# Zero matmuls ahead of the first load, and another order of the work in the last attention step

## The edit

Nine matmuls of a zeroed 128x128 piece of the (still unused) `probs_xg` buffer run on TensorE ahead of its wait for the first weights; VectorE zeroes the piece first. In the last attention step TensorE's work is put in another order: `rank_candidates`, transposes of normalised rows, `list_blocks` and router logits now stand between attention tiles, and between the passes of the last tile. The first gathered block is turned (`turn(0, 0)`) ahead of the logits of tile 2, and those waits for the expert weights stand later. ScalarE's copies for the same step are reordered to match. The arithmetic is the same.

```diff
@@ -57,6 +57,7 @@
 PEELED = 14
 SPLIT_FROM = (0, 4, 6, 9)
 W2_SPLIT_FROM = PEELED - 1
+WARMING = 9
 assert KN == NB == 4 and T == 4 and KF == 2 and COLS == P and BLOCKS % GATHERS == 3 and (BLOCKS - 1 - PEELED) % GATHERS == 0
 
 
@@ -235,6 +236,7 @@
         xn_stored = [sem(f"xn_stored{h}") for h in range(2)]
         weights_stored, last_weights_stored, pads_stored = sem("weights_stored"), sem("last_weights_stored"), sem("pads_stored")
 
+        warm_ready = sem("warm_ready")
         const_pool, const_ready, zeros_ready, gate_ready = sem("const_pool"), sem("const_ready"), sem("zeros_ready"), sem("gate_ready")
 
         q_done, k_done, kT_ready = sem("q_done"), sem("k_done"), sem("kT_ready")
@@ -412,6 +414,7 @@
 
             base = [0]
 
+            nc.vector.memset(probs_xg[:, 0:P], 0.0).then_inc(warm_ready, 1)
             dve.wait_ge(const_pool, 5)
             then(nc.vector.tensor_scalar(col_e_i[:], col_p_i[:], 4, None, ALU.logical_shift_right))
             then(nc.vector.tensor_scalar(col_lb_i[:], col_p_i[:], LB - 1, None, ALU.bitwise_and))
@@ -869,10 +872,10 @@
                     normalise(b - 1, 2, False)
                     normalise(b - 1, 3, False)
                 if last:
+                    shift_rows(b, 0)
                     evacuate_xnT(b - 1, 2, 0)
+                    turn(0, 0)
                     evacuate_xnT(b - 1, 3, 1)
-                    shift_rows(b, 0)
-                    turn(0, 0)
                     shift_rows(b, 1)
                     router_exp(b - 1)
                     return
@@ -1196,23 +1199,32 @@
                 nc.tensor.matmul(ps_blk[:, lo:hi], col_e[:], sel[:, lo:hi], start=True, stop=True).then_inc(slots_done, 1)
 
             def attend(b, t, last=False):
+                attend_start(b, t, last)
+                for n in range(3):
+                    attend_pass(b, t, n, last)
+
+            def attend_start(b, t, last):
 
                 pe.wait_ge(xT_hi_ready, T * b + t + 1)
                 if last:
                     pe.wait_ge(x2_ready, T * (b - 1) + min(t + 2, T))
                 elif t >= 2:
                     pe.wait_ge(exp_done, T * (b + 1) + t)
-                for n, (x_part, p_part) in enumerate(((xT_hi, probsT_hi), (xT_lo, probsT_hi), (xT_hi, probsT_lo))):
-                    if n == 1:
-                        pe.wait_ge(xT_lo_ready, T * b + t + 1)
-                    for k in range(KN):
-                        if t == 0 and n == 0:
-                            pe.wait_ge(pt_hi_ready, KN * b + k + 1)
-                        elif t == 0 and n == 2:
-                            pe.wait_ge(pt_lo_ready, KN * b + k + 1)
-                        mm = nc.tensor.matmul((ps_av_last if last else ps_av)[t][:], x_part[:, k, t * P:(t + 1) * P], p_part[:, k, :],
-                                              start=(n == 0 and k == 0), stop=(n == 2 and k == KN - 1))
-                mm.then_inc(av_done, 1)
+
+            def attend_pass(b, t, n, last):
+
+                x_part, p_part = ((xT_hi, probsT_hi), (xT_lo, probsT_hi), (xT_hi, probsT_lo))[n]
+                if n == 1:
+                    pe.wait_ge(xT_lo_ready, T * b + t + 1)
+                for k in range(KN):
+                    if t == 0 and n == 0:
+                        pe.wait_ge(pt_hi_ready, KN * b + k + 1)
+                    elif t == 0 and n == 2:
+                        pe.wait_ge(pt_lo_ready, KN * b + k + 1)
+                    mm = nc.tensor.matmul((ps_av_last if last else ps_av)[t][:], x_part[:, k, t * P:(t + 1) * P], p_part[:, k, :],
+                                          start=(n == 0 and k == 0), stop=(n == 2 and k == KN - 1))
+                if n == 2:
+                    mm.then_inc(av_done, 1)
 
             def turn(j, buf):
 
@@ -1261,28 +1273,35 @@
             def last_step(b):
 
                 attend(b, 1, True)
+                rank_candidates(0)
+                transpose_xn(b - 1, 0, 0)
                 attend(b, 2, True)
-                rank_candidates(0)
-                for t in range(2):
-                    transpose_xn(b - 1, t, t)
                 list_blocks(0)
-                attend(b, 3, True)
+                transpose_xn(b - 1, 1, 1)
+                attend_start(b, 3, True)
+                attend_pass(b, 3, 0, True)
                 pe.wait_ge(slots_ready, 1)
-                for t in range(2):
-                    logits(b - 1, t)
-                for t in range(2, T):
-                    transpose_xn(b - 1, t, t - 2)
+                logits(b - 1, 0)
+                attend_pass(b, 3, 1, True)
+                transpose_xn(b - 1, 2, 0)
+                logits(b - 1, 1)
+                attend_pass(b, 3, 2, True)
 
                 expert = expert_of(0)
+                pe.wait_ge(xnT_ready, T * (b - 1) + 3)
+                turn(0, 0)
+                logits(b - 1, 2)
+                transpose_xn(b - 1, 3, 1)
                 for k in range(1, KN):
                     pe.wait_ge(w13_loaded[k], 16)
                 pe.wait_ge(w13_lo_ready, 2)
                 pe.wait_ge(w2_loaded, 16 * 3)
-                logits(b - 1, 2)
-                turn(0, 0)
                 logits(b - 1, 3)
                 return expert
 
+            pe.wait_ge(warm_ready, 1)
+            for i in range(WARMING):
+                nc.tensor.matmul(ps_table, probs_xg[:, 0:P], probs_xg[:, 0:P], start=True, stop=True)
             pe.wait_ge(wqk_loaded, 16)
             project(0, 0)
             project(0, 1)
```

## What the kernel has to compute

```python
def _L0_xattn_ref(teacher_logits, teacher_features, Wq, bq, Wk, bk):
    query = jnp.einsum('bnc,dc->bnd', teacher_features, Wq) + bq
    key = jnp.einsum('bnc,dc->bnd', teacher_features, Wk) + bk
    attention = jax.nn.softmax(jnp.einsum('bnd,bmd->bnm', query, key), axis=-1)
    return jnp.einsum('bln,bmn->blm', teacher_logits, attention)

def _L0_ffn_ref(hidden_states, Wg, W1, W2, W3, bias):
    x = hidden_states.reshape(-1, 512)
    routing_weights = jax.nn.sigmoid(x @ Wg.T)
    _, top_k_index = jax.lax.top_k(routing_weights + bias, 2)
    top_k_weights = jnp.take_along_axis(routing_weights, top_k_index, axis=1)
    top_k_weights = top_k_weights / top_k_weights.sum(axis=-1, keepdims=True)
    one_hot = jax.nn.one_hot(top_k_index, 8)
    expert_w = jnp.einsum('tk,tke->te', top_k_weights, one_hot)
    h1, h3 = jnp.einsum('th,efh->tef', x, W1), jnp.einsum('th,efh->tef', x, W3)
    g = jax.nn.silu(h1) * h3 * expert_w[:, :, None]
    return jnp.einsum('tef,ehf->th', g, W2)

x = x + jnp.tanh(g_xattn[0]) * _L0_xattn_ref(_layernorm(x), ctx_1024, Wq, bq, Wk, bk)
x = x + jnp.tanh(g_ffn[0]) * _L0_ffn_ref(_layernorm(x), Wg, W1, W2, W3, bias)
```

## The kernel as it stood

| what | before |
|---|---|
| time, median of 3 runs (lowest to highest) | 377.68 us (375.32 to 380.17) |
| span of the profiled execution | 373.7 us |
| that execution's own time | not recorded apart from the three runs; its span is the number to set its rows against |
| PE busy | 330.9 us (89%) |
| POOL busy | 198.6 us (53%) |
| share of the chain that ended last: DMA, PE, DVE | 40%, 23%, 13% |
| of that, scatters with addition (`out<-plain_ops,scatter_tok`) | 34% |
| gather of one block, issue to landing (median of 39) | 3.5 us |

### One profiled run, no edit

How to read it: one execution, slowest core, us unless ns; L and a number is a source line. 1 busy time by engine, 2 the same in 40 slices (tenths; PEclk the granted TensorE clock), 3 DMA queues, 4 the chain that set the end, 5 groups by cost and what they waited for, 6 DMA issues and landing times.

```text
span 373.7 us, 6150 instructions
## 1 busy us (share of the span) xinstructions
PE 330.9 (89%) x1566; PEld 237.0 (63%) x1567; DVE 188.5 (50%) x485; ACT 149.3 (40%) x266; POOL 198.6 (53%) x288
## 2 busy tenths in 40 slices
PE   4689999798999999999999989998999989999800
PEld 1255768575867745667767767776776767677500
DVE  2377647967695558754894283333333323333200
ACT  2665663554343445653824422322322232233100
POOL 1735851763543734866674665555554655555231
PEclk9999999897899689999999999999999999999975
DMA  6999378149707450554536445455456545554332
GB/s 208 386 407 430 120 231 332 57 119 357 311 0 265 135 169 23 122 85 89 93 78 116 84 89 90 87 107 93 88 102 106 91 89 110 95 95 93 56 56 28
DMA packets 21762, 53.16 MB, mean 142 GB/s; under 512 B 3728, under 2 KB 3760, under 8 KB 20848
## 3 DMA queue, kind: packets, MB, share of 16 engines
q0 software_dynamic: 8800, 20.64, 30.0%
q1 hardware_dynamic: 12944, 32.31, 23.6%
HBM read 33.74 MB, written 19.21 MB: 142 GB/s over the span
## 4 chain that ended last, share of the span: by engine, by line
DMA 40%; PE 23%; DVE 13%; issue 11%; POOL 5%; ACT 3%; POOLq 1%; SPq 1%; DVEq 1%; ACTq 0%
DMA out<-plain_ops,scatter_tok 34%; PE ps_e L1317 6%; PE ps_a L1213 4%; DMA rows_sb<-x_rows 3%; PE ps_e L1213 2%; DMA xT_sb<-x_cols 2%; PE ps_e L1131 2%; PE ps_e L1142 2%; PE ps_a L1337 2%; DVE hots L549 2%; DVE split_ops L445 1%; POOL scatter_tok L1070 1%; DMA probs_xg<-xn_dram,gather_tok 1%; PE ps_t L1221 1%; POOL probs_xg L1065 1%
## 5 line engine op out<-in xcount | busy, mean ns | idle before, releaser
L1076 POOL DMA_INDIRECT out<-plain_ops,scatter_tok x39 | 65.1, 1669 | 67.9 <-DMA out<-plain_ops,scatter_tok 45.2
L669 DVE SCALAR_TENSOR_TENSOR plain_ops<-plain_ops,probs_xg,ps_e 128x256 f32<-128x256 f32 x39 | 18.7, 480 | 83.0 <-ACT plain_ops L920 79.7
L1065 POOL DMA_INDIRECT probs_xg<-xn_dram,gather_tok x39 | 42.2, 1081 | 30.8 <-POOL gather_tok L1062 30.8
L926 ACT COPY plain_ops<-ps_a 128x512 f32<-128x512 f32 x39 | 22.9, 587 | 80.2 <-DMA out<-plain_ops,scatter_tok 65.6
L1317 PE MATMUL ps_e<-w,split_ops 128*128 x137 | 38.4, 396 | 0.0
L920 ACT ACTIVATE plain_ops<-ps_e 128x256 f32<-128x256 f32 x39 | 14.9, 383 | 56.3 <-PE ps_e L1317 56.3
L1317 PE MATMUL ps_e<-w_hi,split_ops 128*128 x78 | 36.9, 481 | 0.0
L1317 PE MATMUL ps_e<-split_ops 128*128 x136 | 35.2, 337 | 0.0
L1213 PE MATMUL ps_a<-split_ops 128*128 128x512 f32 x96 | 31.5, 469 | 2.7 <-ACT split_ops L791 2.4
L1062 POOL COPY gather_tok<-slot_tok 128x1 int32 (+1 forms) x39 | 31.5, 807 | 3.9 <-DVE blk_e L579 3.6
L1317 PEld LDWEIGHTS ps_e<-split_ops 128*128 128x128 f32 x136 | 25.6, 189 | 5.4 <-issue 1.2
(11 more groups left out here) (169 smaller groups left out, 679.9 us busy)
## 6 DMA issues: line engine op xcount, KB each, us to landing
w<-w SPq DMA_DIRECT2D x5, 2048.0 KB, 12.7
rows_sb<-x_rows SPq DMA_DIRECT2D x8, 512.0 KB, 4.6
xT_sb<-x_cols SPq DMA_DIRECT2D x4, 1024.0 KB, 7.4
out<-rows_sb SPq DMA_DIRECT2D x8, 512.0 KB, 2.9
xn_dram<-rows_sb SPq DMA_DIRECT2D x8, 512.0 KB, 4.8
plain_ops<-ctx_cols SPq DMA_DIRECT2D x4, 512.0 KB, 6.8
w<-w SPq DMA_DIRECT2D x2, 1024.0 KB, 9.7
probs_xg<-xn_dram,gather_tok POOLq DMA_INDIRECT x39, 3.5
```

The source lines that it names most:

```text
L926: nc.scalar.copy(y_sb[:, par, :], ps_a[par][:]).then_inc(y_ready, 1)
L1065: nc.gpsimd.indirect_dma_start(xg[:, buf, :], None, xn_dram[0:rows, :], bass.IndirectOffsetOnAxis(ap=gather_tok[:, buf:buf + 1], axis=0)). ...
L1076: nc.gpsimd.indirect_dma_start(out[0:rows, :], bass.IndirectOffsetOnAxis(ap=scatter_tok[:, par:par + 1], axis=0), y_sb[:, par, :], None, c ...
```

## Measured

The kernel now needs 1.2% more time.

The changed kernel takes 383.13 us (median of 4 runs, 381.06 to 384.13) where the kernel before takes 377.23 us (4 runs, 375.32 to 380.17). Some executions run longer at a lower granted clock, and all ratios in this document leave those out. The ratio here is 1.0121, with a 95% interval of 1.0069 to 1.0172: the changed kernel is slower by 1.2%, about 4.6 us (the two medians are 5.9 us apart). The prediction was 375.5 us, a gain. The profiled execution of the changed kernel took 381.06 us and spans 379.4 us.

The account below looks back on a forecast made before the run. The prediction took the late half to be bound by TensorE, nearly always busy, and its clock. Savings of 2.7 and 0.5 us less 1.0 made 2.2: 377.7 - 2.2 = 375.5 us, between 371.5 and 379.3.

Parts of the forecast that it names:

- The zero matmuls: Kernel start: projections might fall from 6.64 us toward half, but energies start at 12.93 either way; 0 us gained.
- strongest way to a slower kernel: Start: TensorE idle 4.2 us, clock falls, energies to first attention tile 2.6 us longer, late stretch still slow; 380.3 us total.
- gain of 3.2 us of clock in `hidden` of block 0: First expert matmuls: clock mostly holds through the logits; six matmuls save 2.7 us, the block's other three 0.5.
- late third gather: Behind block 0's `hidden`: issued at 133.17, landing 3.5 us later, late for TensorE; takes back 1.0 us.
- Ranking ahead of the second attention tile: Last attention step: ranking input at about 115 us, a 1.7 us wait, hidden only if the first gather's landing sets the pace.
- what the last step costs or saves goes through to the scatters: Late half: experts follow without a gap and the end scatters queue behind them, so its 2.2 us gain counts in full.

## Looking back

### Why the prediction was wrong

The prediction said 375.5 us, a gain of 2.2 us; the ratio of 1.012 says a loss of about 4.6 us. The main cause is the new order of the work around the first gathered block: from the issue of its gather to `hidden`, its first expert matmuls, it took 9.55 us, before 6.74. That is 2.81 of the 3.37 us that the profiles show lost at the first scatter; 1.12 us were lost ahead of the gather's issue, and `hidden` took 0.56 us less. The zero matmuls are a second cause: they make the kernel before slower, but how much of the changed kernel's loss is theirs is not shown. Where the rest of the 4.6 us lies is open.

- **The zero matmuls cost time.** The prediction gave them nothing, because the first energies wait for ScalarE, which copies the x columns first. The wait was read rightly: the energies started at 13.56 us, before at 12.93 (the x columns were 0.63 us later). The step that failed is that work which waits either way is therefore free to be made faster. The projections ended earlier, TensorE stood idle for 3.49 us ahead of the energies, not 1.21, and they ran with a granted clock of 0.66 over 13 to 18 us (1.00 before), in 5.40 us, not 3.92. The first attention tile came at 23.40 us, before at 21.37. The zero matmuls alone made the kernel before 2.0% slower (1.27 to 2.73%), with energies of 6.60 us; with the idle time filled by 14 more they took 3.93 us and the ratio was 0.997 (0.990 to 1.003). In the changed kernel their share is not shown: the lag of 2.0 us was 0.3 us at the `ranks` matmuls of the second batch, two versions without zero matmuls had their first attention tile at 22.61 and 23.04 us, and with the start filled the changed kernel was 0.8% slower (0.4 to 1.1%), which overlaps 1.2% (0.7 to 1.7%). The prediction had this mechanism, with 2.6 us, as its strongest way to a slower kernel, but kept it out of the sum, and its 380.3 us out of the range. Of the engine's two levels, 1.2 and 2.4 GHz, the energies had the lower one for most of their time. The Trainium skill, "TensorE: Matmul & The Clock Gate", section "What's actually happening", has it that the throttled state is the default and activity lifts it; by that rule a wait can undo what went before, and the trace agrees, with 0.91 in the 4 us of idle time and 0.57 behind it where the zero matmuls stood alone.
- **Main cause: the order around the turn of the first block.** The prediction counted a gain of 3.2 us of clock in `hidden` of block 0 and took back 1.0 us for a late third gather. It put what now stands between the first gather and `hidden` at nothing, and that is the step that failed most: it measured 2.81 us. The turn (the transposes of the gathered block) waits for a copy that ScalarE makes only after the shift of rows, and starts at 128.01 us, although a gather issued at 122.87 lands some 3.5 us later, at about 126.4. Behind the turn come, one after the other, the logits of tile 2, the transposes of tile 3, a copy by ScalarE and the logits of tile 3; before, only the logits of tile 3 did. The order alone made the kernel 1.1% slower (0.4 to 1.8%), with 9.27 us from the gather's issue to `hidden`; with the transposes, copies and logits put ahead of the turn it was 7.11 us and 0.2% (-0.3 to 0.7%).
- **The clock was not held where it was needed.** The prediction let it hold through the logits and `hidden`. It did hold from 123 to about 130 us, which the attention passes between the logits can have done, and fell after 2.16 us of idle TensorE and the light work behind it. `hidden` then took 5.50 us in the chain, before 6.07: 0.6 us gained, not 3.2. That was the mis-sized term. It also leaves a rival for part of the loss. With the start filled and ten more matmuls put into TensorE's wait ahead of the turn, the order unchanged, the ratio was 0.999 (0.994 to 1.003), and 1.008 without the ten. So a clock that holds may give back as much as the order costs; no trace of a typical run shows whether it did.
- **The third gather was not late.** It was issued at 134.28 us, and the turn of its block ran at 142.74 without a wait. Even with the predicted gain the term would have been about 0.5 us by the rows of before, an estimate: landing at 133.17 + 3.5 = 136.7, against a turn at 139.38 - 3.2 = 136.2.
- **Ranking ahead of the second attention tile.** Its wait of 1.76 us was named and taken as hidden behind the gather. With that wait still in place (1.74 us), but the turn behind the other work, the kernel was within 0.2% of the kernel before: right, as far as that interval goes.
- **Nothing given back later.** The loss at the scatter of block 0 was 3.37 us and at block 12 still 3.44 us, so it was right that what the last step costs or saves goes through to the scatters.

The sizes do not add up: 2.0% and 1.1% apart, 1.2% together, 0.8% with only the start filled. Two things in the traces are in the way. Each fall of the clock lands elsewhere from one execution to the next. And the slow overlap of VectorE and GpSimd that the last section shows stands in the profiles of the zero matmuls alone, of the order alone and of the changed kernel with one or both waits filled, but not in those of the two kernels that took the losses away again, of the kernel before and of the changed kernel. It comes at about 102 to 112 us, ahead of all that the order changes. Whether the unprofiled runs have it is not known, so the 2.0% and the 1.1% may hold some of it. What is free of it is the start of the energies and the distance from the gather's issue to `hidden`.

### What to carry to other kernels

Warming TensorE pays only if something waits for what it does next; if not, faster work means a longer idle time, and the clock may be lost just before the work that matters, as the 3.49 us of idle time and the energies of 5.40 us did here. When work is moved to keep an engine busy, follow the chain from the last landing to the next large stage, copies by other engines included: what now stands behind the landing was added to the time here (9.55 against 6.74 us), although TensorE's busy share hardly moved (88 against 89%). Fill a wait with what is ready, ahead of the wait and not behind it.

### What the runs showed of the hardware

- **A wait of 2.8 us that is harmless in one execution costs the clock in another.** TensorE waits for the softmax from about 17 to 20 us in every version whose energies ran at full clock. In the kernel before the stretch from 18 to 24 us had a granted clock of 1.00; with the start warmed and filled it was 0.72 (3.92 and 3.93 us of energies, 2.82 and 2.83 us of wait). It was 0.72 too with the new order alone, whose program up to there is that of the kernel before.
- **VectorE's one-hot rows take from 1.22 to 2.33 us, by what GpSimd does.** The program is the same up to there in the two kernels that differ in the turn alone, and the trace of VectorE (start, us, what) has, in the new order alone:

```profile
101.74 2.32 DVE L542 TENSOR_TENSOR hots<-iota_f,pos_row 128x1024 fp32r<-128x1024 f32 x1
103.98 5.08 DVE L551 TENSOR_SCALAR hots<-iota_f,pos_col,val 128x128 fp32r<-128x128 f32 x8
```

  and with the turn behind the logits:

```profile
101.71 1.22 DVE L542 TENSOR_TENSOR hots<-iota_f,pos_row 128x1024 fp32r<-128x1024 f32 x1
102.85 4.08 DVE L551 TENSOR_SCALAR hots<-iota_f,pos_col,val 128x128 fp32r<-128x128 f32 x8
```

  GpSimd's subtraction of the x columns began at 101.68 in the first, beside the long operation, and took 3.53 us for two; it began at 102.94 in the second and took 2.63 us. VectorE was 2.1 us later with its low parts for attention, TensorE waited 2.70 us for them, and the clock fell again (0.64 over 112 to 122 us, 1.00 in the second). The two executions were level at 99.5 us (`ranks` at 99.55 and 99.53), and the first gather was issued at 124.56 in the first and 122.39 in the second: 2.2 us that the overlap and the clock after it cost, and not the edit. In the profile before, with no subtraction beside them, the eight column operations took 2.14 us. The Trainium skill, "GPSIMD Engine Reference", section "1. Specifications", says that GpSimd shares its SBUF interfaces with VectorE and contends with its instructions of two SBUF inputs; the first of the two rows is such a one, and the trace agrees, with 2.32 against 1.22 us.
- **The tail's pace differs between profiles.** A scatter with addition takes 5.45 us in the profile before and 5.61 us in that of the kernel with the zero matmuls and the filled idle time, whose ratio to the kernel before is 0.997. That one was taken on a chip on which the kernel before itself took 381.49 us, not 377.23. Over 25 scatters the difference is 4 us, as much as the whole effect, so a single pair of profiles could not have told the change's part apart.
